# Graph-attention and mixture-of-experts kernel on eight cores: another order and another form of the last group's normalization and column terms

## The diff under test

The column terms of the last group are no longer taken from the normalized, transposed and split rows. `w_arow` is `W @ a[d:]` as a row in every partition, less its mean; it is made once, after the last expert of the first group. Since a row less its mean is orthogonal to a constant, `layernorm(x) . w` is `(x . w_arow) / std`: one fused multiply-and-sum per tile on VectorE, one multiplication by 1/std, and four matmuls of the broadcast column with the identity. Centring, transposes and split of the last group remain, for Wh, in bank 7. The centring is shared by VectorE and GpSimd. The last group's copy, transposes, sum and statistics are done in two halves, the variance plus eps on VectorE. In the last group's expert loop the column terms and Wh of chunk 2 come one expert sooner, and so do the masked scores and the maximum of the front; the front exp, transposes and value tiles are put into other places of the engines' orders, and the spills of the first two front steps go from VectorE to ScalarE. `own_values_pe` can be called for some chunks alone.

```diff
         own_a = sb("own_a", [P, OWN])
+        w_arow = sb("w_arow", [P, D])
+        w_arow_mean = sb("w_arow_mean", [P, 2])
+        dot_col = sb("dot_col", [P, GROUP])
+        b_col = sb("b_col", [P, GROUP])
         order = sb("order", [P, GROUP, EXPERTS])
...
+        def w_arow_pe(pe):
+            pe.wait_ge(w_a_rep, 1)
+            pe.transpose(bank[6][:, 0:D], w_arep[:, :], ident[:, :]).then_inc(w_arow_turned, 1)
+        def w_arow_dve(dve):
+            dve.wait_ge(w_arow_turned, 1)
+            dve.tensor_reduce(w_arow_mean[:, 0:1], bank[6][:, 0:D], AX.X, ALU.add).then_inc(w_arow_step, 1)
+            dve.wait_ge(w_arow_step, 1)
+            dve.tensor_scalar(w_arow_mean[:, 1:2], w_arow_mean[:, 0:1], 1.0 / D, None, ALU.mult).then_inc(w_arow_step, 1)
+            dve.wait_ge(w_arow_step, 2)
+            dve.tensor_scalar(w_arow[:, :], bank[6][:, 0:D], w_arow_mean[:, 1:2], None, ALU.subtract)\
+               .then_inc(w_arow_step, 1)
         def b_pe(pe, g):
...
-        def b_act(act, g):
+        def b_act(act, g, scale=1.0 / WSCALE):
             held(act, (b_ready, g + 1), (a_done, 1))
...
                 act.activation(z[:, u, bass.ts(g, GW)], bank[6][:, :], ACT.Prelu, bias=own_a[:, u:u + 1],
-                               scale=1.0 / WSCALE, alpha=SLOPE).then_inc(b_done, 1)
+                               scale=scale, alpha=SLOPE).then_inc(b_done, 1)
...
         def wh_pe(pe, g):
-            held(pe, (b_done, OWN * (g + 1)))
+            held(pe, (b_done, OWN * (g + 1)), (post.lo_done, GROUPS + g + 1))
             for u in range(GROUP):
...
         POST_AT = {"stats": 1, "turn": 4, "hi": 4, "lo": 4, "a": 5, "b": 6, "wh": 7}
-        POST_AT_LAST = {"stats": 1, "turn": 4, "hi": 4, "lo": 4, "b": 6, "wh": 7}
-        SCORES_AT_LAST = {4: 0, 6: 1, 8: 2}
+        POST_AT_LAST = {"stats": 1, "turn": 4, "hi": 4, "lo": 4, "b": 5, "wh": 6}
+        SCORES_AT_LAST = {2: 0, 3: 1, 6: 2}
...
                     w_a_pe(pe)
+                if g == 0 and e == EXPERTS - 1:
+                    w_arow_pe(pe)
                 if g > 0:
...
                     w_a_dve(dve)
+                if g == 0 and e == EXPERTS:
+                    w_arow_dve(dve)
                 if g == 0 and e == W_A_AT + 2:
...
                     own_scores_dve(dve, SCORES_AT_LAST[e])
+                    if SCORES_AT_LAST[e] == FRONT[-1]:
+                        own_max_dve(dve, 0)
...
             "out_ready", "normed", "neg_done", "neg_exp", "added", "x_done", "hidden", "fired", "mixed_in",
-            "weighed_in")}
+            "weighed_in", "dotted", "b_col")}
         OWN_W = OWN * P
...
         OUT_BANKS = ((2, 3), (4, 7))
-        SPILLED_BY = ("dve", "dve", "act", "act", "act", "dve", "dve", "act")
+        SPILLED_BY = ("act", "act", "act", "act", "act", "dve", "dve", "act")
         part_max = sb("part_max", [P, 2, OWN])
...
-        def own_values_pe(pe, part, u):
+        LAST_BANKS, LAST_XN_BANK = (4, 7), 7
+        LAST_POST = GROUPS + LAST
+        HALF_W = GW // 2
+        def last_tile(u):
+            return x[:, GROUP * LAST + u, :]
+        def last_copy_act(act, h):
+            held(act, (mixed_in, EXPERTS * GROUPS), (moe_turned, LAST))
+            mine = slice(h * HALF_W, (h + 1) * HALF_W)
+            act.activation(oT[:, mine], bank[OUT_OF_GROUP[LAST]][:, mine], ACT.Copy).then_inc(moe_copied, 1)
+        def last_turn_pe(pe, h):
+            held(pe, (moe_copied, LAST + 1 + h), (weighed, EXPERTS * GROUPS), (at[0].s["normed"], TILES))
+            for t in range(2):
+                mm = pe.transpose(bank[LAST_BANKS[h]][:, t * P:(t + 1) * P],
+                                  oT[:, (2 * h + t) * P:(2 * h + t + 1) * P], ident[:, :])
+            mm.then_inc(moe_turned, 1)
+        def last_add_dve(dve, h):
+            held(dve, (moe_turned, LAST + 1 + h), (skip_added, GROUPS))
+            mine = x[:, GROUP * LAST + 2 * h:GROUP * LAST + 2 * h + 2, :]
+            dve.tensor_tensor(mine, mine, tiles_of(LAST_BANKS[h])[:, 0:2, :], ALU.add).then_inc(out_added, 1)
+        def last_stats_dve(dve, h):
+            held(dve, (out_added, LAST + 1 + h), (post.aggregated, GROUP * LAST_POST))
+            for u in (2 * h, 2 * h + 1):
+                dve.bn_stats(post.stats[:, u, :], last_tile(u)).then_inc(post.stats_done, 1)
+        def last_var_dve(dve):
+            held(dve, (post.stats_done, GROUP * (LAST_POST + 1)),
+                 (post.centred, GROUP * LAST_POST - post.elsewhere), (post.rstd_done, LAST_POST))
+            for u in range(GROUP):
+                dve.bn_aggr(post.mv[:, u, :], post.stats[:, u, :]).then_inc(post.aggregated, 1)
+            held(dve, (post.aggregated, GROUP * (LAST_POST + 1)))
+            dve.tensor_scalar(post.var[:, :], post.mv[:, :, 1], EPS, None, ALU.add).then_inc(post.var_done, 1)
+        def last_rstd_gp(gp):
+            held(gp, (post.var_done, LAST_POST + 1))
+            gp.tensor_tensor(post.rstd[:, :], post.var[:, :], minus_half[:, 0:GROUP], ALU.pow).then_inc(post.rstd_done, 1)
+        def last_dots_dve(dve):
+            held(dve, (w_arow_step, 3), (out_added, LAST + 2))
+            for u in range(GROUP):
+                dve.tensor_tensor_reduce(att[:, u, :], last_tile(u), w_arow[:, :], 1.0, 0.0,
+                                         ALU.mult, ALU.add, dot_col[:, u:u + 1]).then_inc(own["dotted"], 1)
+            held(dve, (own["dotted"], GROUP), (post.rstd_done, LAST_POST + 1))
+            dve.tensor_tensor(b_col[:, :], dot_col[:, :], post.rstd[:, :], ALU.mult).then_inc(own["b_col"], 1)
+        def last_b_pe(pe):
+            held(pe, (own["b_col"], 1), (wh_done, LAST), (b_done, OWN * LAST))
+            for u in range(GROUP):
+                mm = pe.matmul(bank[6][:, u * P:(u + 1) * P], b_col[:, u:u + 1].broadcast_to([P, P]), ident[:, :],
+                               start=True, stop=True)
+            mm.then_inc(b_ready, 1)
+        def last_centre_dve(dve):
+            held(dve, (post.rstd_done, LAST_POST + 1), (post.turned, LAST_POST))
+            for u in (0, 1):
+                dve.tensor_scalar(post.xn[:, u, :], last_tile(u), post.mv[:, u, 0:1], post.rstd[:, u:u + 1],
+                                  ALU.subtract, ALU.mult).then_inc(centred_dve, 1)
+        def last_centre_gp(gp):
+            held(gp, (post.rstd_done, LAST_POST + 1), (post.negated, GROUPS), (post.turned, LAST_POST))
+            for u in (2, 3):
+                gp.tensor_scalar(post.xn[:, u, :], last_tile(u), post.neg[:, u:u + 1], post.rstd[:, u:u + 1],
+                                 ALU.add, ALU.mult).then_inc(post.centred, 1)
+        def last_norm_turn_pe(pe):
+            held(pe, (out_added, LAST + 2))
+            for u in range(GROUP):
+                if u == 0:
+                    held(pe, (centred_dve, GROUP + 2))
+                if u == 2:
+                    held(pe, (post.centred, GROUP * LAST_POST - post.elsewhere + 2))
+                mm = pe.transpose(bank[LAST_XN_BANK][:, u * P:(u + 1) * P], post.xn[:, u, :], ident[:, :])
+            mm.then_inc(post.turned, 1)
+        def own_values_pe(pe, part, u, mine=None):
             chunks = (FRONT, BACK)[part]
             held(pe, (wh_done, chunks.stop))
-            for q in chunks:
+            for q in mine or chunks:
                 held(pe, own_spilled(OWN_STEPS.index((u, q))))
...
                                    start=t == GROUP * chunks.start, stop=t == GROUP * chunks.stop - 1)
-            mm.then_inc(own["out_ready"], 1)
+            if q == chunks[-1]:
+                mm.then_inc(own["out_ready"], 1)
...
                     gate_exp_gp(gp, g + 1)
+            last_rstd_gp(gp)
             norm_neg_gp(gp, post, GROUPS + LAST, LAST)
-            norm_rstd(gp, post, 2 * GROUPS - 1)
-            norm_centre_gp(gp, post, GROUPS + LAST, LAST, LAST)
+            last_centre_gp(gp)
             norm_rstd(gp, pre, I1, tiles=OWN)
...
                 experts_act(act, g)
-            moe_copy_act(act, LAST)
-            for u in range(OWN):
-                own_exp_act(act, 0, u)
-            norm_hi(act, post, GROUPS + LAST, LAST, POST_BANK)
-            own_spill(act, "act", 2)
-            b_act(act, LAST)
-            for c in range(3, 6):
+            own_exp_act(act, 0, 0)
+            for h in range(2):
+                last_copy_act(act, h)
+            for c in (0, 1):
                 own_spill(act, "act", c)
-            wh_act(act, LAST)
+            own_exp_act(act, 0, 1)
+            for c in (2, 3, 4):
+                own_spill(act, "act", c)
+            b_act(act, LAST, 1.0)
+            norm_hi(act, post, GROUPS + LAST, LAST, LAST_XN_BANK)
             for u in range(OWN):
...
             own_scale_act(act)
-            own_spill(act, "act", 6)
+            wh_act(act, LAST)
             own_spill(act, "act", 7)
...
                 experts_pe(pe, g)
-            moe_turn_pe(pe, LAST)
-            for c in range(2):
+            for c in (0, 1):
```

(32 more changed lines are left out.)

## What the kernel has to compute

```python
x = x + elu(softmax(where(adj > 0, q @ k.T / sqrt(d), neg)) @ v)   # q, k, v of layernorm(x)
n = layernorm(x)
x = x + n + sum_e combine[:, e] * (gelu(n @ w1[e] + b1[e]) @ w2[e] + b2[e])   # top 2 of 8 experts
h = layernorm(x)
Wh = h @ W
e = leaky_relu(Wh @ a[:d] + (Wh @ a[d:]).T, 0.2)          # a row term plus a column term
x = x + elu(softmax(where(adj > 0, e, -9e15), axis=1) @ Wh)
x = x + moe(layernorm(x))                                  # top 2 of 8 experts, hidden 256, relu
```

## Where the time went without the edit

| | us |
|---|---|
| measured, median of 3 runs (lowest to highest) | 285.11 (284.62 to 285.88) |
| the profiled execution: its time | 285.48 |
| its span (slowest of 8 cores; all: 281.3 to 283.5) | 283.5 |
| TensorE busy | 238.3 (84%) |
| VectorE busy | 195.6 (69%) |
| ScalarE busy | 153.7 (54%) |
| GpSimd busy | 108.9 (38%) |

### Its profile

One profiled execution on the slowest core, in us unless ns is written; L12 is line 12 of the kernel. 1 busy time (PEld: TensorE's weight loads), 2 busy tenths in 40 slices (PEclk: granted clock), 3 DMA queues, 4 the chain that ended last, 5 costly groups with the idle time before them and its releaser, 6 DMA issues.

```text
span 283.5 us, 4675 instructions; the slowest of 8 cores (281.3 to 283.5 us)
## 1 busy us (share of the span) xinstructions
PE 238.3 (84%) x1538; PEld 159.3 (56%) x1538; DVE 195.6 (69%) x600; ACT 153.7 (54%) x264; POOL 108.9 (38%) x123
## 2 busy tenths in 40 slices
PE   2686859989999999999879868977989987596695
PEld 1442535667777777677657523433545433485495
DVE  1856777688989899988936348788486556355534
ACT  1454456666757576667566554733636545561342
POOL 2899713555555554450500061293281030400100
PEclk9998897999999999999979999999999999599599
DMA  6867454416343434940000000000000000000000
GB/s 171 237 212 227 147 168 152 139 60 197 132 162 136 157 141 148 290 157 1 0 2 2 0 1 0 0 2 0 1 2 0 1 0 2 0 0 3 0 0 21
DMA packets 6797, 21.78 MB, mean 77 GB/s; under 512 B 1491, under 2 KB 4214, under 8 KB 4470
## 3 DMA queue, kind: packets, MB, share of 16 engines
q1 hardware_dynamic: 6624, 21.28, 22.8%
q10 hardware_dynamic: 150, 0.20, 0.3%
HBM read 21.35 MB, written 0.13 MB: 76 GB/s over the span
## 4 chain that ended last, share of the span: by engine, by line
issue 36%; PE 29%; DVE 15%; POOL 13%; ACT 3%; DMA 2%; POOLq 0%; DVEq 0%
PE bank L455 10%; PE bank L541 6%; PE bank L501 6%; DVE z L478 5%; DVE pT L514 3%; POOL post_xn L204 3%; POOL pre_xn L204 3%; PE bank L1373 3%; PE bank L1354 2%; DMA x<-in_x 2%; POOL pre_rstd L191 2%; ACT pT L519 1%; POOL post_rstd L191 1%; POOL gm_e L688 1%; DVE first_stats L253 1%
## 5 line engine op out<-in xcount | busy, mean ns | idle before, releaser
L432 POOL TENSOR_SCALAR mask_slot<-slotA 128x1024 bf16<-128x1024 int32 x14 | 50.9, 3636 | 50.9 <-DVE mx L478 50.8
L519 ACT ACTIVATE pT<-bank 128x512 f16<-128x512 f32 x64 | 38.0, 597 | 41.3 <-PE bank L501 41.0
L541 PE MATMUL bank<-pT,v 128*128 128x256 f16 x384 | 52.3, 276 | 0.0
L514 DVE TENSOR_TENSOR pT<-bank,pT 128x512 f16<-128x512 f32 x64 | 42.6, 686 | 12.2 <-ACT pT L519 11.4
L455 PE MATMUL bank<-xT,tT 128*128 128x512 f16 x192 | 48.3, 403 | 0.5 <-DVE xT L321 0.4
L501 PE MATMUL bank<-ident,z 128*128 128x128 f32 x256 | 38.9, 276 | 9.8 <-DVE pT L514 7.7
L541 PEld LDWEIGHTS bank<-pT,v 128*128 128x128 f16 x384 | 37.9, 99 | 4.2
L501 PEld LDWEIGHTS bank<-ident,z 128*128 128x128 f32 x256 | 30.1, 142 | 15.8 <-issue 10.3
L478 DVE CUSTOM_DVE_ANT_0 z<-bank,mask_slot 128x512 f32<-128x512 f32 x56 | 35.2, 684 | 0.6
L810 PE MATMUL bank<-hid_ring,w2a 128*128 128x512 f32 x64 | 33.5, 604 | 2.4 <-DVE hid_ring L799 2.2
L490 ACT ACTIVATE z<-z,neg_max 128x2048 f32<-128x2048 f32 x16 | 31.9, 1993 | 2.4 <-DVE neg_max L482 2.4
(11 more groups left out here) (189 smaller groups left out, 356.7 us busy)
## 6 DMA issues: line engine op xcount, KB each, us to landing
slotA<-in_adj SPq DMA_DIRECT2D x16, 1024.0 KB, 6.0
x<-in_x SPq DMA_DIRECT2D x4, 256.0 KB, 5.5
w1b_raw<-in_w1b SPq DMA_DIRECT2D x1, 1024.0 KB, 10.9
w2b<-in_w2b SPq DMA_DIRECT2D x1, 1024.0 KB, 12.8
raw<-in_w1a SPq DMA_DIRECT2D x1, 512.0 KB, 7.1
w2a<-in_w2a SPq DMA_DIRECT2D x1, 512.0 KB, 7.6
raw<-in_wqkv ACTq DMA_DIRECT2D x1, 192.0 KB, 4.2
out<-x SPq DMA_DIRECT2D x1, 128.0 KB, 1.8
```

Of the source, the lines that this page charges most:

```text
L432: return eng.tensor_scalar(mask_of(n)[:, cols], adj_slot[:, n % ADJ_RING, cols], 0.0, MASKED, ALU.is_le, ALU.mult)
L514: eng.tensor_tensor(pT16[:, u // 2, keys, 1, rows], src, pT16[:, u // 2, keys, 0, rows], ALU.subtract).then_inc(A.s[f"spilled{q % 2}"], 1)
L519: eng.activation(pT16[:, u // 2, keys, 0, rows], src, ACT.Copy).then_inc(A.s["spilled_hi"], 1)
L541: mm = pe.matmul(bank[6 + w][:, 0:PAIR * P], v16[:, j, s, :], pT16[:, w, j, t, :], start=j == 0 and n == 0, stop=j == TILES - 1 and n == 2)
```

## A guess before measuring

The prediction took a serial chain after the last expert mix, with TensorE idling 4 us, to bound the kernel. Last value 6 us sooner, less 0.5 us for extra operations and delays: 285.1 - 5.5 = 279.6 us, range 277.8 to 282.4.

## Measured

Run time went down by 1.6%.

The changed kernel took 280.69 us (median of 4 runs, 280.22 to 281.16); the kernel before took 285.05 us in the runs beside it. The ratio is 0.984, with a 95% interval of 0.982 to 0.986: 4.4 us or 1.5% faster. The profiled execution took 281.16 us, with spans of 277.3 to 278.8 us over the cores. All times of kernels here are of executions in which both dies ran alike; in some executions one die's cores showed a lower granted clock, and the same kernels then took 300 to 314 us.

The account below looks back on a forecast made before the run.

Parts of the forecast that it names:

- The sum for this stretch: Last expert mix to last value: Prelu near 245.9 us, last exp about 249.8, last value about 253.3, 6 us sooner.
- Its estimate of 1.2 us for the dot products: Last group's column terms: dot products take 1.2 us on VectorE, hidden under the 1.04 us power on GpSimd.
- the clock would stay near full: Behind the last mix: front transposes and 12 value tiles fill TensorE's idle time, probably near full clock; no separate size.
- The prediction's stated way to the other side: Behind the last mix: ScalarE's queue, spills, clock 0.50 and expert-loop stalls eat the gain; about 287 us; slower 0.03.
- the last mix ends some 0.8 us sooner: End of the expert loops: the third chunk's wait for Prelu goes, so the last mix ends some 0.8 us sooner.
- 0.5 us off for new small operations and delays of the loop: First group and expert loop: 0.5 us taken off the 6 us gain for extra small operations and loop delays.
- the 24 us behind are untouched: Behind the last value matmul, to the kernel's end: these 24 us stay as they were.

## Afterwards

### Why the prediction was nearly right, and what it missed

The prediction was 279.6 us (range 277.8 to 282.4), a gain of 5.5 us; measured were 280.69 us, a gain of 4.4 (ratio 0.984, 0.982 to 0.986).

**The main cause.** The gain comes from front work (exp, transposes and value tiles of the first three chunks) moved into TensorE's idle time behind the last expert mix. From that mix to the last value matmul the kernel before took 20.79 us, the changed one 15.23; TensorE's idle time in it fell from 5.4 to 1.5 us and, at full clock throughout, its busy time from 15.4 to 13.7 us. With the front moved but the column terms made the old way the stretch took 17.15 us and the kernel 282.4 us (before: 285.2). With the dot products kept but the front put back it took 21.3 us and the kernel 285.3 us, no gain, though the Prelu passes on its column terms began 3.7 us sooner behind the mix than in the kernel before: TensorE still had all its front values to do. So the dot products are worth 1.9 us of the stretch on top of the moved front; without it, in the one order that was run (all front values ahead of Wh), they brought nothing.

**The sum for this stretch was right.** It had the last value 15.5 us behind the mix (253.3 less 237.8); it was 15.2. Its steps fit as well: Prelu 8.1 us behind the mix, measured 7.9; the last exp done 12.0 us behind it, measured 11.8. Only the front exp came sooner than forecast, 0.7 us ahead of the mix's end instead of 1.1 us behind it. It named the mechanism too: front transposes and 12 value tiles fill the idle time, and column terms skip centring, transposes and split. Its estimate of 1.2 us for the dot products had no source; they took 0.9 us on the slowest core and were hidden under the power, as it said.

**The clock.** The prediction took it that the clock would stay near full while front work fills the idle time, and it did, at 1.00 in all eight cores. Where TensorE only waits for other engines this is worth little: the kernel before, with 30 transposes that nobody reads in its idle time, kept 1.00 too; its own matmuls took 1.7 us less, but it waited 1.2 us more, for the centring and the split above all, and the stretch shortened by 0.5 us only. Once the idle time is filled it counts: with the front moved but the column terms made the old way the stretch took 17.1 us in the five cores that kept 1.00, and 18.5 us in the three that were at 0.50 for 3.4 us of it. No core of the changed kernel fell to 0.50 there, so how its 5.6 us split between filled idle time and clock is not shown beyond this. The prediction's stated way to the other side, front values at 0.50, did not come about, and for its 287 us it gave no sum.

**What failed first: "the last mix ends some 0.8 us sooner", because the third chunk's wait for Prelu goes.** The wait did go, but it was only 0.28 us of TensorE's time, and the loops became 0.56 us longer, since two other waits grew. First, the masked scores of chunks 0 and 1 now ran on VectorE while GpSimd centred the third group: the four centrings took 2.69 us instead of 1.75, the power before them 1.33 instead of 1.04, and TensorE waited 1.34 us for them instead of 0.21. With these scores two experts later they took 1.74 and 1.04 us again, and loops and stretch together were 0.98 us shorter (279.95 us measured). Second, the scores of chunk 2 and the front's maximum now stand ahead of the last expert's hidden tile in VectorE's order, and the last mix waited 0.46 us for that tile; a wait of 0.64 us for another hidden tile, two experts earlier, went. The prediction had 0.5 us off for new small operations and delays of the loop, against 0.8 on the other side: this term came out 0.9 us too good. The new operations of the first group, which it named, cost nothing. The Trainium skill, "SBUF — State Buffer", section "Who interferes with whom", describes such contention between VectorE instructions with two SBUF inputs and GpSimd instructions that read SBUF; the trace agrees.

**What failed second: "the 24 us behind are untouched".** Their code is, their time isn't: the last 17.12 us became 17.83. TensorE idles 4.0 us ahead of them in both kernels, and its clock falls to 0.50. With filler transposes in this pause the clock stayed at 1.00 and the last stretch took 15.41 us in every core, the kernel 278.5 us. So the lower clock cost 1.7 us before and 2.4 us after the change. The Trainium skill, "TensorE: Matmul & The Clock Gate", Part 1, says that the rate depends on how busy TensorE has been recently; that agrees. The clock was not low for longer, but later: it was at 0.50 for 6.8 us in all cores of the changed kernel and in six of eight before (3.4 us in the other two), and it fell 1.0 to 1.6 us ahead of the next transposes in those six, between 0.4 us ahead of them and 0.5 us behind them in the changed kernel. So less of it lay in the pause. Why it fell later was not shown. Each kernel's clock was read in one execution, and in the kernel with the sum taken whole, the same code from the pause on, single cores took from 16.5 to 18.0 us for this stretch; how much of the 0.7 us belongs to the change and how much to that execution is open.

**A part that did nothing.** The sum, copy and statistics in halves: with copy, transposes, sum and statistics of the last group taken whole the stretch was 15.23 us again and the kernel 280.9 us. The prediction counted nothing on them, rightly.

The misses of 0.9 and 0.7 us, less the 0.3 us by which the stretch itself came out shorter than forecast, are 1.3 us; between 279.6 and 280.7 lie 1.1 us, the same within the spread of the measured times.

### What to carry to other kernels

When one engine idles in a serial chain and is then busy without a gap to the end of the stretch, shortening the chain gains little (here nothing); move that engine's later work into the hole first, then shorten the chain (here 1.9 us more). Before moving VectorE operations with two inputs in SBUF, look at what GpSimd does at that place: a centring on another engine's critical path took half as long again. And code behind a change is not a constant as long as TensorE's clock falls in or near a pause ahead of it: what it costs hangs on how much of the low stretch lies in the pause.

### What the runs showed of the hardware that was not expected

- Fused score operations of 128x512 on VectorE, both inputs in SBUF, stretched single GpSimd operations of 128x128 from 0.45 to as much as 0.97 us.
- Dot products of 128x128 on VectorE, also with both inputs in SBUF, did not stretch GpSimd's power: it took 1.02 us beside them and 1.04 us in the kernel before. So two SBUF inputs alone do not tell what such a pair costs.
- 30 transposes that nobody reads, 3.44 us in a 4.0 us pause, kept the clock at 1.00 and made the changed kernel 2.2 us faster (280.69 to 278.53 us), the largest effect of one small edit in this study; 30 such transposes in the idle time of the kernel before gave nothing measurable (285.14 beside 285.21 us).
- The code behind the 4.0 us pause took 15.4 us with the clock kept at 1.00. Without that it took from core to core of one kernel 16.5 us, where the clock was at 0.50 for 3.4 us, to 18.0 us, where it was for 6.8.
